# Causal attention and a routed expert layer: score products of paired heads, halved loads and stores, and shifted side work

### Which function is being tuned?

```python
def reference(x, Wkqv, bkqv, Wp, bp, r_ln_s, r_ln_b, router_w, router_b, e_ln_s, e_ln_b, w1, b1, w2, b2):
    # x [4, 512, 128]; Wkqv [16, 128, 2*128 + 8]; Wp [128, 128]; w1 [8, 512, 128]; w2 [8, 128, 512]
    def attn(x):
        y = einsum('bnd,hde->bhne', x, Wkqv) + bkqv[None, :, None, :]
        k, q, v = y[..., :128], y[..., 128:256], y[..., 256:]
        A = einsum('bhnd,bhmd->bhnm', q, k) / sqrt(128)
        A = softmax(where(tril(ones((512, 512))), A, -inf), axis=-1)
        return einsum('bhnm,bhmd->bnhd', A, v).reshape(4, 512, 128) @ Wp + bp
    def ffn(x):
        xf = x.reshape(-1, 128)                                   # 2048 tokens
        logits = _ln(xf, r_ln_s, r_ln_b) @ router_w.T + router_b  # 8 experts
        topw, topi = top_k(softmax(logits), 2)
        gates = zeros((2048, 8)).at[arange(2048)[:, None], topi].set(topw / sum(topw))
        ys = vmap(lambda ls, lb, W1, B1, W2, B2:
                  gelu(_ln(xf, ls, lb) @ W1.T + B1, approximate=False) @ W2.T + B2)(e_ln_s, e_ln_b, w1, b1, w2, b2)
        return einsum('te,etd->td', gates, ys).reshape(x.shape)
    x = _layernorm(x + attn(x))
    return _layernorm(x + ffn(x))
```

### What was edited?

Five things are changed.

- **Paired heads.** Key tile 3, with 128 query columns, is no longer multiplied in each head's own group. An odd step multiplies it for itself and for the head before at once, 256 columns from two neighbouring buffers of the folded x (now four buffers, and four blocks of the last diagonal). Its scores lie in the third bank. An even step's exponentials are taken in parts of 512, 384 and 256 columns, an odd step's in parts of 512, 768 and 128, and the masks follow.
- **Weight preparation** goes to every third step (4, 7, ... 25) in place of every second, and the transposition of the first layer's biases to step 32. The clearing of the slots is issued within the first four experts' loads.
- **Routing.** The gates (R6) and the scatters of a batch begin a step later; the third batch sends one row group a step for four steps and the other four behind attention, where before it sent two a step. The last batch's routing stages are moved among the expert tiles, and so are the tables.
- **Loads back.** Each batch is loaded in halves by both queues.
- **The last batch's end.** VectorE normalises two of its four tiles and ScalarE two, each pair with a store of its own.

```diff
--- before.py
+++ after.py
@@ -16,7 +16,7 @@
 G = H * B
 VS = 32
 NP = 5
-TB = 3
+TB = 4
 VW = DH + 1
 NK = (2 * T + E * (P - 1)) // P
 
@@ -24,7 +24,7 @@
 LEVELS = [(2 * b * N - E * (P - 1)) // P for b in (B - 2, B - 1)] + [NK]
 KF = NK - LEVELS[-2]
 VC = H * DH + H
-V_ALL_AT = 2 * TB * N + 2 * (JT + 1) * P + 4 * JT + 4 * JT + 3 * N // 2 + N + 8 * JT + H + NT * H + 2 * VC
+V_ALL_AT = 2 * TB * N + 2 * JT * P + 4 * P + 4 * JT + 4 * JT + 3 * N // 2 + N + 8 * JT + H + NT * H + 2 * VC
 SLOTS = 128 * 152
 ZW = D + 3
 NZ, NY = 16, 12
@@ -54,7 +54,7 @@
 
 
 MID = {"O0": 11, "O1": 18, "A": 19, "C": 20, "S": 20, "V": 21, "F": 22, "Z": 22, "Y": 23, "G": 23, "J": 24, "R1": 24, "R2": 24, "R3": 25, "R4": 25,
-       "Q": 26, "H": 26, "R5": 26, "R6": 26}
+       "Q": 26, "H": 26, "R5": 26, "R6": 27}
 MID_AT = {}
 for _b in range(B - 1):
     for _name, _at in MID.items():
@@ -62,13 +62,13 @@
 MID_AT.setdefault(16 * (B - 1) + MID["O0"], []).append(("O0", B - 1))
 
 
-SENDS = {16 * _b + 27 + _n: (_b, [_n]) for _b in range(B - 2) for _n in range(2 * JT)}
-SENDS |= {16 * (B - 2) + 27 + _n: (B - 2, [2 * _n, 2 * _n + 1]) for _n in range(JT)}
-B1_AT = 22
+SENDS = {16 * _b + 28 + _n: (_b, _n) for _b in range(B - 2) for _n in range(2 * JT)}
+SENDS |= {16 * (B - 2) + 28 + _n: (B - 2, _n) for _n in range(JT)}
+B1_AT = 32
 X_AT = {b - 1: b for b in range(1, B)}
 V_AT = {3: 2, 5: 3, 6: 4, 7: 5, 8: 6, 9: 7}
-PREP_AT = {4 + 2 * e: e for e in range(E)}
-TABLE_AT = {43: ("count", 0), 44: ("experts", 0), 45: ("slots", 0), 59: ("count", 1), 60: ("experts", 1), 61: ("slots", 1)}
+PREP_AT = {4 + 3 * e: e for e in range(E)}
+TABLE_AT = {44: ("count", 0), 45: ("experts", 0), 46: ("slots", 0), 60: ("count", 1), 61: ("experts", 1), 62: ("slots", 1)}
 
 
 def wait(eng, sem, value):
@@ -205,7 +205,8 @@
 
         m_all = sb("m_all", [P, H, 2, D], f32r, early)
         t_s = [sb("t_hi", [P, TB, N], f32r, early), sb("t_lo", [P, TB, N], f32r, early)]
-        diag = [sb(f"diag{p}", [P, JT + 1, P], f32r, early) for p in range(2)]
+        diag = [sb(f"diag{p}", [P, JT, P], f32r, early) for p in range(2)]
+        last_diag = sb("last_diag", [P, 4, P], f32r, early)
         row_max = sb("row_max", [P, 4, JT], f32, early)
         row_tot = sb("row_tot", [P, 2, JT], f32, early)
         shift = sb("shift", [P, 2, JT], f32, early)
@@ -244,7 +245,8 @@
         ps_t = ctx.enter_context(nc.psum_tensor("ps_t", [P, 512], f32))
         ps_o = ctx.enter_context(nc.psum_tensor("ps_o", [P, 512], f32))
         banks = [ps_rows[:, i, :] for i in range(3)] + [ps_sT[:, i, :] for i in range(3)] + [ps_t[:, :], ps_o[:, :]]
-        sT = ps_sT[:].rearrange("p a n -> p (a n)")[:, 0:SC]
+        sT = ps_sT[:].rearrange("p a n -> p (a n)")
+        pair_at, m2_at = 2 * N, 2 * N + 2 * P
         spare_bank = banks[2]
 
 
@@ -309,6 +311,7 @@
         s_fmv, s_frstd = sem("final_moments"), sem("final_rstd")
         s_fin = [sem(f"final{b}_ready") for b in range(B)]
         s_out = [sem(f"out{b}_stored") for b in range(B)]
+        s_fin_half, s_out_half = sem("half_of_last_final_ready"), sem("half_of_last_out_stored")
 
         block = ctx.enter_context(nc.Block())
 
@@ -335,10 +338,10 @@
 
 
 
-        TILE_PE = {(0, "T"): ["P"], (1, "L1"): ["N"], (1, "T"): ["A"], (2, "L1"): ["C"], (3, "T"): ["G"], (4, "L1"): ["J"], (5, "T"): ["Q"]}
-        TILE_ACT = {(1, "gelu"): ["A"], (3, "gelu"): ["G"], (4, "first"): ["Y"], (5, "gelu"): ["H"]}
-        TILE_DVE = {(0, "y"): ["E"], (1, "first"): ["N"], (2, "first"): ["C", "S"], (2, "y"): ["Z"], (4, "h"): ["R1", "R2"], (5, "first"): ["R3", "R4"],
-                    (5, "h"): ["R5"], (6, "h"): ["R6"], (8, "h"): ["count"], (9, "h"): ["experts"], (10, "h"): ["slots"]}
+        TILE_PE = {(0, "T"): ["P"], (1, "L1"): ["N"], (1, "T"): ["A"], (2, "L1"): ["C"], (3, "T"): ["G"], (4, "L1"): ["J"], (4, "T"): ["Q"]}
+        TILE_ACT = {(1, "gelu"): ["A"], (3, "gelu"): ["G"], (4, "first"): ["Y"], (5, "first"): ["H"]}
+        TILE_DVE = {(0, "y"): ["E"], (1, "first"): ["N"], (2, "first"): ["C", "S"], (2, "y"): ["Z"], (4, "h"): ["R1", "R2", "R3", "R4"],
+                    (5, "first"): ["R5", "R6"], (7, "h"): ["count"], (9, "h"): ["experts"], (11, "h"): ["slots"]}
         SENDS_AT = 2
         FIRST_OF_LEVEL = {0: 0, LEVELS[0]: 1, LEVELS[1]: 2}
         LATE = B - 1
@@ -347,10 +350,11 @@
             return bk.rearrange("p (j n) -> p j n", j=JT)
 
 
-        def load_y(b):
-
-            src = y_dram[2 * b * N:2 * (b + 1) * N, :].rearrange("(j p i) d -> p j (i d)", p=P, i=2)
-            return y_in[:, b * JT:(b + 1) * JT, :, :].rearrange("p j i d -> p j (i d)"), src
+        def load_y(b, half):
+
+            t = b * JT + half * JT // 2
+            src = y_dram[2 * t * P:2 * (t + JT // 2) * P, :].rearrange("(j p i) d -> p j (i d)", p=P, i=2)
+            return y_in[:, t:t + JT // 2, :, :].rearrange("p j i d -> p j (i d)"), src
 
 
         @block.sync
@@ -388,10 +392,11 @@
             sp.wait_ge(s_clear, 1)
             for e in range(E):
                 load_weights(e)
-                for i, tiles in enumerate((P, SLOTS // P - P)):
-                    empty = z[i][0:tiles].rearrange("p j n -> p (j n)")
-                    regions = slots[i * P * P:i * P * P + tiles * P, :].rearrange("(p r a) n -> p r (a n)", p=tiles, a=JT)[:, e * JT:(e + 1) * JT, :]
-                    sp.dma_start(regions, empty.unsqueeze(1).to_broadcast([tiles, JT, JT * ZW])).then_inc(s_cleared, 16)
+                for r in range(2 * e, 2 * e + 2) if e < E // 2 else ():
+                    for i, tiles in enumerate((P, SLOTS // P - P)):
+                        empty = z[i][0:tiles].rearrange("p j n -> p (j n)")
+                        regions = slots[i * P * P:i * P * P + tiles * P, :].rearrange("(p r a) n -> p r (a n)", p=tiles, a=JT)[:, r * JT:(r + 1) * JT, :]
+                        sp.dma_start(regions, empty.unsqueeze(1).to_broadcast([tiles, JT, JT * ZW])).then_inc(s_cleared, 16)
             for e in range(E):
                 sp.dma_start(w2_s[:, e], w2T_in[e].rearrange("(c h) d -> h c d", c=HC)).then_inc(s_w2_in, 16)
 
@@ -412,13 +417,19 @@
                 fetch_tile(k)
             for i in range(NY):
                 sp.wait_ge(s_yout[i], 16 * len(range(i, NK, NY)))
-            for b in (0, 2):
-                sp.dma_start(*load_y(b)).then_inc(s_yin[b], 16)
             for b in range(B):
+                sp.dma_start(*load_y(b, 0)).then_inc(s_yin[b], 16)
+            for b in range(B - 1):
                 sp.wait_ge(s_fin[b], 1)
                 sp.dma_start(out[b].rearrange("(j p) d -> p j d", p=P), x_out[:, b, :, :]).then_inc(s_out[b], 16)
+            last = out[LATE].rearrange("(j p) d -> p j d", p=P)
+            sp.wait_ge(s_fin_half, 1)
+            sp.dma_start(last[:, 2:JT, :], x_out[:, LATE, 2:JT, :]).then_inc(s_out_half, 16)
+            sp.wait_ge(s_fin[LATE], 1)
+            sp.dma_start(last[:, 0:2, :], x_out[:, LATE, 0:2, :]).then_inc(s_out[LATE], 16)
             for b in range(B):
                 sp.wait_ge(s_out[b], 16)
+            sp.wait_ge(s_out_half, 16)
 
 
         @block.gpsimd
@@ -472,11 +483,15 @@
 
                 pool.wait_ge(s_exp, g + 1)
                 pool.sem_inc(s_seen, 1)
-                for at in (0, 7 * P):
-                    stride = 4 * P if at == 0 else P
-                    view = p32[:, g % NP, at:at + 2 * stride].rearrange("p (a n) -> p a n", a=2)[:, :, 0:P]
+                mine, before_it = p32[:, g % NP, :], p32[:, (g - 1) % NP, :]
+                if g % 2 == 0:
+                    views = [mine[:, 0:8 * P].rearrange("p (a n) -> p a n", a=2)[:, :, 0:P], mine[:, 8 * P:9 * P].unsqueeze(1)]
+                else:
+                    views = [mine[:, 0:8 * P].rearrange("p (a n) -> p a n", a=2)[:, :, 0:P], mine[:, 7 * P:9 * P].rearrange("p (a n) -> p a n", a=2),
+                             before_it[:, 7 * P:8 * P].unsqueeze(1)]
+                for view in views:
                     ins = pool.affine_select(out=view, in_=view, compare_op=ALU.is_ge, fill=0.0, base=0,
-                                             pattern=[[0, 2], [1, P]], channel_multiplier=-1)
+                                             pattern=[[0, view.shape[1]], [1, P]], channel_multiplier=-1)
                 ins.then_inc(s_mask, 1)
 
             def spread_shift(g):
@@ -492,8 +507,8 @@
                 pool.tensor_tensor(shift[:, q, :], c, row_tot[:, q, :], ALU.subtract).then_inc(s_shift, 1)
                 pool.wait_ge(s_shift, 2 * g + 2)
                 wait(pool, s_sT, g - 1)
-                pool.tensor_tensor(diag[q][:, 0:JT, :], ident_b, shift[:, q, :].unsqueeze(2).to_broadcast([P, JT, P]), ALU.mult)
-                pool.tensor_tensor(diag[q][:, JT, :], ident[:], shift[:, q, JT - 1:JT].to_broadcast([P, P]), ALU.mult).then_inc(s_diag, 1)
+                pool.tensor_tensor(diag[q][:], ident_b, shift[:, q, :].unsqueeze(2).to_broadcast([P, JT, P]), ALU.mult)
```

(56 more changed lines are left out.)

### Where does the old version spend its time?

The page is one execution under the profiler, slowest core; times in us unless marked ns, Lnnn a source line. Parts: engine busy times, 40 slices in busy tenths (PEclk is TensorE's granted clock), DMA queues, the critical chain, the costliest instruction groups (busy, mean ns, idle before and its releaser), DMA issues.

```text
span 448.6 us, 9410 instructions
## 1 busy us (share of the span) xinstructions
PE 402.6 (90%) x2814; PEld 336.4 (75%) x2814; DVE 310.2 (69%) x1091; ACT 214.3 (48%) x386; POOL 275.7 (61%) x543
## 2 busy tenths in 40 slices
PE   4999998989999899999989999998899889999700
PEld 3787877777787778878777787876767779999600
DVE  7885879576857856565798556779548887776443
ACT  2464446455464544537434453654355445555304
POOL 4199476675675579767467966847825477444513
PEclk9999999999999999999999999999999999999955
DMA  8900455453920000000000013010220023210153
GB/s 268 324 20 1 151 172 182 163 195 131 298 74 0 2 19 13 20 0 2 2 6 14 21 64 92 0 49 14 71 53 26 27 78 103 77 51 31 41 187 94
DMA packets 30591, 35.22 MB, mean 79 GB/s; under 512 B 3008, under 2 KB 20704, under 8 KB 30544
## 3 DMA queue, kind: packets, MB, share of 16 engines
q1 hardware_dynamic: 26640, 27.83, 20.1%
q0 software_dynamic: 2272, 4.71, 3.1%
q10 hardware_dynamic: 1632, 2.10, 1.5%
HBM read 18.66 MB, written 15.96 MB: 77 GB/s over the span
## 4 chain that ended last, share of the span: by engine, by line
PE 69%; DVE 11%; POOL 7%; issue 6%; DMA 3%; ACT 2%; DVEq 1%; POOLq 0%; SPq 0%; ACTq 0%
PE ps_o L1182 8%; PE ps_sT L1169 7%; PE ps_sT L1129 7%; PE ps_sT L1130 7%; PE ps_sT L1128 6%; PE ps_rows L1144 6%; PE ps_sT L1359 6%; PE ps_t L1128 3%; PE ps_t L1129 2%; PE ps_t L1130 2%; PE ps_rows L1128 2%; DVE row_scratch L768 2%; PE ps_rows L1130 2%; PE ps_rows L1129 2%; POOL diag L495 2%
## 5 line engine op out<-in xcount | busy, mean ns | idle before, releaser
L768 DVE CUSTOM_DVE_ANT_0 row_scratch<-ps_rows,causal_row 128x256 bf16<-128x256 f32 (+3 forms) x256 | 110.3, 486 | 53.8 <-PE ps_rows L1144 52.9
L627 ACT ACTIVATE p<-ps_sT,p_bias 128x512 f32<-128x512 f32 x64 | 44.0, 687 | 111.9 <-PE ps_sT L1169 111.9
L478 POOL TENSOR_SCALAR_AFFINE_SELECT p<-p 128x256 f32<-128x256 f32 x128 | 51.3, 425 | 53.9 <-ACT p L628 53.1
L1129 PE MATMUL ps_sT<-t_lo,xt_hi 128*128 128x512 f32 (+3 forms) x256 | 82.0, 320 | 0.0
L1130 PE MATMUL ps_sT<-t_hi,xt_lo 128*128 128x512 f32 (+3 forms) x256 | 82.0, 320 | 0.0
L1128 PE MATMUL ps_sT<-t_hi,xt_hi 128*128 128x512 f32 (+3 forms) x256 | 81.3, 318 | 0.2 <-ACT p L627 0.2
L1169 PE MATMUL ps_sT<-diag,onesr 128*128 128x512 f32 (+1 forms) x192 | 72.3, 376 | 3.7 <-POOL diag L496 3.6
L495 POOL TENSOR_TENSOR diag<-ident,shift 128x512 fp32r<-128x512 f32 x64 | 67.1, 1048 | 5.0
L759 DVE SCALAR_TENSOR_TENSOR t_lo<-ps_t,t_bias,t_hi 128x512 fp32r<-128x512 f32 x64 | 47.8, 747 | 29.9 <-ACT t_hi L621 29.9
L621 ACT ACTIVATE t_hi<-ps_t,t_bias 128x512 fp32r<-128x512 f32 x64 | 44.0, 688 | 37.2 <-PE ps_t L1130 37.1
L628 ACT ACTIVATE p<-ps_sT,p_bias 128x768 f32<-128x768 f32 x64 | 57.2, 894 | 0.0
(11 more groups left out here) (247 smaller groups left out, 723.5 us busy)
## 6 DMA issues: line engine op xcount, KB each, us to landing
slots<-z_lo SPq DMA_DIRECT2D x8, 1048.0 KB
z_in<-slots SPq DMA_DIRECT2D x39, 65.5 KB, 1.9
w_raw<-in_w1T SPq DMA_DIRECT2D x8, 256.0 KB, 2.8
w_rows<-in_w SPq DMA_DIRECT2D x8, 256.0 KB, 3.1
w_s<-in_w2T SPq DMA_DIRECT2D x8, 256.0 KB, 5.7
b_b<-hidden_biases SPq DMA_DIRECT2D x4, 512.0 KB, 3.7
slots<-z_hi SPq DMA_DIRECT2D x8, 196.5 KB
wkT<-in_wkT SPq DMA_DIRECT2D x4, 258.0 KB, 6.5
```

The lines of the kernel that those rows point to most:

```text
L478: ins = pool.affine_select(out=view, in_=view, compare_op=ALU.is_ge, fill=0.0, base=0, pattern=[[0, 2], [1, P]], channel_multiplier=-1)
L768: ins = dve.tensor_tensor_reduce(row_scratch[:, bk, at:at + n], ps_rows[:, bk, at:at + n], causal_row[:, N - n:N], 1.0, 2 * MASKED, ALU.ad ...
L1129: pe.matmul(dst, lhs[0], rhs[1], start=False, stop=False)
```

### How fast was the old version?

| what | value |
|---|---|
| median of 3 runs | 450.6 us (450.04 to 451.18) |
| the profiled execution's own time | 450.34 us |
| its span | 448.6 us |
| TensorE (PE) busy | 402.6 us, 90% |
| VectorE (DVE) busy | 310.2 us, 69% |
| GpSimd (POOL) busy | 275.7 us, 61% |
| ScalarE (ACT) busy | 214.3 us, 48% |
| mean DMA rate | 79 GB/s |
| chain that ended last | PE 69%, DVE 11%, POOL 7%, issue 6%, DMA 3%, ACT 2% |

### What was expected?

TensorE was taken to bound attention, so what leaves its queue comes off the end: 10 (pairing) - 1 (ScalarE) + 1 (diagonal waits) + 1.5 (end) = 11.5 us, giving 439.1 us, range 434.5 to 445.

### Did it help?

Change in run time: -1.0%.

| | before | after |
|---|---|---|
| median | 450.6 us (450.01 to 451.5, 5 runs) | 446.83 us (444.05 to 447.1, 5 runs) |
| ratio of after to before | | 0.990, 95% interval 0.9872 to 0.9927 |
| profiled execution's own time | 450.34 us | 444.05 us |
| its span, mean granted clock | 448.6 us, 0.975 | 442.3 us, 0.978 |
| four other executions: span, clock | | 445.0 to 445.3 us, 0.964 to 0.974 |

The kernel became 0.7 to 1.3% faster, 3.8 us by the medians. The profiled execution happens to be the fastest of the five by 2.6 us. The others have a lower mean clock, and that turns out to matter.

What follows compares the result with a forecast made beforehand.

Steps and rivals of the forecast that it cites:

- the pairing: TensorE's queue in attention: a pair of heads falls from 1.14 to 0.82 us, saving 10 us over 32 pairs.
- routing done later: Attention steps where batches are scattered: 4 us more lost, counted only in the case for a slower kernel.
- way to the other side: Odd steps: late second bank costs TensorE 0.4 us in 32 pairs, later routing 4 us; 452.5 us; slower 0.05.
- the reserve for it: ScalarE's exponentials in attention: 0.2 us more on even steps, 0.4 on odd; only 1 us taken off the gain.
- The preparation: Attention's waits for GpSimd's diagonals: spreading preparation and thinning the third batch's scatters give back 1 us.
- The end: Last batch: 1.5 us saved, from ScalarE's halved work, the half store and the earlier first load.
- the halving: Last batch: ScalarE's 1.65 us are halved, saving 0.8 us.
- the half store and the first load together: Kernel's end: storing the last batch in halves and an earlier first load give another 0.7 us.

### Why was the prediction wrong?

The direction was right and the size was not: 439.1 us was forecast with a range from 434.5 us, and 446.8 us was measured, 1.8 us above the range's upper end of 445. A gain of 11.5 us was forecast and one of 3.8 us came.

**The main cause.** What made the kernel faster is the pairing: alone it takes the old kernel from 450.9 to 445.9 us, 5.0 us. What kept the whole change at 3.8 us is the new place of the two tile tables, which costs 4.6 us. With the tables alone moved back to their old steps, the changed kernel takes 442.2 us, and with the last of the two alone 443.4 us. The forecast's sum put nothing on them; routing done later stood only in its way to the other side, as 4 us lost where batches are scattered. The two failed steps, then, are a term left at nothing (the tables) and one taken twice too large (the pairing, below).

The last table keeps VectorE busy from 314.16 to 317.60 us, between the last row maxima and the low part of the first expert tile. The next tile's transposition, and behind it in TensorE's queue the last head's scores, wait for that low part: TensorE stood idle for 3.04 us, and for 0.32 us with the tables back. Part of this is made up at once: from the first to the third tile's transposition it takes 8.65 us, and 6.97 us with the tables back, so at full clock the last table costs 1.7 us. The first table makes one step of attention (step 47) last 5.20 us instead of 3.99.

**An idle stretch can cost more than its length.** In a profile of the changed kernel with only the gates moved back a step, the same wait of 3.03 us was followed by a granted clock of 0.57 for 4 us; ten matmuls ran at the lower of its two levels, 1.2 GHz, and the third transposition came 1.55 us later than at full clock. With this the last table costs 3.3 us (10.22 us for 6.92 with that table back), which fits the 3.4 us by the medians. In the changed kernel's own profile the same wait was followed by full clock, and that execution took 444.05 us. Its other executions took 446.7 to 447.1 us at mean clocks of 0.964 to 0.974, against 0.978. With the last table back the mean clock was 0.976 to 0.977 in all four and the times lay within 0.5 us. So the clock is the likely reason for the rest of the tables' price, but this is argued and not shown: in the timed executions only the mean clock was seen, not the place, and one such stretch accounts for 1.55 of the 2.8 us by which their spans are longer than the profiled one.

The Trainium skill, "TensorE: Matmul & The Clock Gate", section "What's actually happening", says that the clock follows how busy the engine has lately been, and that the number of slow matmuls at a kernel's start differs between runs of one kernel. These runs show such a difference in mid-kernel: idle times of 3.03 and 3.04 us, in two kernels that differ only in the place of the gates, were followed by 0.57 once and by 1.00 once.

**The pairing: right mechanism, wrong size.** The forecast took 10 us, 0.32 us for each of 32 pairs, less 1 us for ScalarE. With the pairing alone 5.0 us came. The single durations were right within 10%: quiet steps show 3.44 us for 3.81 in even heads and 3.89 for 3.81 in odd ones, 0.29 us a pair. The failed step is the multiplication by all 32 pairs. It holds only where TensorE's own queue sets the length of a step. Nine steps of attention fell short of it, and 2.5 us are missing there; in six of the nine TensorE waited for VectorE or GpSimd and the saving became a longer wait (9.72 us for 9.79 in two steps together), in three the cause is open. Another 0.9 us went in attention's last step, where two scatters stood ahead of a diagonal.

That 128-column matmuls start hardly sooner after each other than 256-column ones was right: 0.11 and 0.12 us. "TensorE: Matmul & The Clock Gate" of the Trainium skill, section "Back-to-back issue gap", says that in a stream of weight loads and matmuls the spacing is set by both, about 81 ns for 128 columns. This kernel's trace shows more, 0.11 us, and the measurement decides; no run here separates the weight load's share.

**ScalarE: right, and the reserve for it was not needed.** Even steps pay 0.16 us and odd ones 0.37 us more, where 0.2 and 0.4 were estimated. TensorE's waits for the exponentials are 0.2 us in all, in both kernels, so the strongest way to the other side, a late release of the banks, did not happen.

**The preparation: the gain was undersized and its price was missed.** A gain of 1 us was put on fewer waits for the diagonals. With the spread preparation and the earlier clearing alone in the old kernel (the two were not separated), these waits fell from 3.6 to 0.6 us and three steps became 3.8 us shorter, because GpSimd had been waiting 14.8 us for the loads of weight rows and made its diagonals behind them. But this kernel took 449.5 us for 450.7, 1.2 us less and no more. Stretched to step 25, the last expert's preparation meets the first batch's routing on VectorE, TensorE waits 2.05 us, the clock falls to 0.55 for 3.4 us, and 3.0 us are given back in two steps, half of it by the clock.

**The later gates** were counted only in the way to the other side. Putting them back shortened three steps by 0.4 us each and changed nothing in the time (446.84 us; 442.5 us with the tables back as well, 442.2 us with the tables alone). In the changed kernel VectorE makes the gates right ahead of the division of heads that TensorE waits for, so the collision exists; two things were seen of why removing it brought nothing. The wait for the divided heads only moved to the row maxima (4.4 us less there, 3.7 us more here). And the wait in step 27 is now a single one of 2.12 us; it was followed by full clock in one profile (the step took 6.69 us) and by half the clock in another (8.23 us), which costs 1.5 us, as much as the gates' earlier place saves. That this is what happens in the timed executions too fits their mean clock of 0.970, but isn't shown.

**The end: 1.5 us were forecast, 0.9 us came, and not from where it was expected.** The halving of ScalarE's last work was right as a duration (0.88 us for 1.65), but ScalarE ends 0.76 us sooner after the first sum and the span then lasts 0.75 us longer behind it (5.19 us for 4.44): the last half store took 2.8 us from issue to landing, behind the third batch's store and the other half, all three issued within 1.1 us, where the whole store before had taken 2.3 us alone. All of the gain, 0.86 us, lies ahead of the first batch's sum, where the loads in halves arrive sooner (the first sum starts 4.1 us after their issue, before 5.0 us). The forecast had put 0.8 us on the halving and 0.7 us on the half store and the first load together. The last batch's routing at its new places was not forecast; from the third to the last tile's transposition the changed kernel is 0.7 us faster (88.88 us for 89.56). No run took these two parts alone.

### What carries over to other kernels?

A saving in the busiest engine's queue is worth its full amount only in the steps that this engine sets. Count the steps that end in a wait for another engine and leave them out of the sum. When side work moves along a table of steps, read what stands behind it in its engine's queue and which step it now shares. One small table, 3.4 us of work on an engine that is busy 71% of the time, cost 3.4 us at its new place, more than half of what the main rewrite brought. A shorter last piece of work is a gain only if what follows it takes no longer than before; here the stores came closer together. To a wait of 2 to 3 us on TensorE add what a lowered clock may cost, here about 1.5 us.

### What did the runs show of the hardware?

- The granted clock fell after waits of 2.05, 2.12 and 3.03 us and did not fall after others of 2.12 and 3.04 us at the same places. Matmuls of 512 columns then start 0.43 to 0.44 us apart instead of 0.23 us. The stretch lasts 3 to 4 us and cost 1.5 us; behind it the windows show 0.94 to 1.00, while matmuls went on.
- A profiled execution can be the lucky one: it was 2.6 us faster than its four sisters, and the mean granted clock told them apart (0.978 against 0.964 to 0.974).
- The exponential of 128 columns takes 367 ns and that of 768 columns 894 ns, so a further instruction costs ScalarE about 0.26 us beyond its columns (estimated as 367 - 128 x (894 - 367) / 640 ns).
- Stores of half the size did not land sooner when issued close together: 3.1 and 2.8 us for two of 128 KB right behind one of 256 KB, against 2.3 us for 256 KB alone.
